# Cross-attention by pairs of batches: scores two pairs ahead of the transposes, turned sums taken up three pairs behind

### What is the reference?

```python
def _L1_xattn_ref(q_encodings, k_encodings, v_encodings, mask, W_q, b_q, ...):
    H = 16; DK = 8
    q = _split_heads(q_encodings @ W_q + b_q)     # 16 batches, 16 heads, 56 queries
    k = _split_heads(k_encodings @ W_k + b_k)     # 1,500 keys
    v = _split_heads(v_encodings @ W_v + b_v)
    scores = jnp.einsum('bhqd,bhkd->bhqk', q, k) / jnp.sqrt(jnp.float32(DK))
    scores = jnp.where(mask, jnp.float32(-1000000000.0), scores)
    attn = jax.nn.softmax(scores, axis=-1)
    ctx = jnp.einsum('bhqk,bhkd->bhqd', attn, v)
    ...
    return ctx @ W_o + b_o
```

### Which lines change?

TensorE makes the scores of pairs 0 and 1 before the first pass, and those of `u + 2` in pass `u`. VectorE takes up the sums of `u - 3` behind pair `u`, and the last three at the end. The same is done in the loop over further chunks. The number of operations is the same.

```diff
             def chunk(n):
                 pe.wait_ge(a_v, 4 * n + 4)
                 scores(n, 0)
+                scores(n, 1)
                 if first(n):
 
                     pe.matmul(PS[:, 6, :], C("zero")[0:1, :], C("ones")[0:1, 0:1].to_broadcast([1, 512]), start=True,
@@
                 for u in range(NT):
                     N = NT * n + u
-                    if u + 1 < NT:
-                        scores(n, u + 1)
+                    if u + 2 < NT:
+                        scores(n, u + 2)
                     if u >= 2:
                         turn(n, u - 2)
                     if u:
@@
                     dve.wait_ge(bo_ps, 1)
                     dve.scalar_tensor_tensor(X[:], PS[:, 7:8, 0:128].to_broadcast([128, NT, 128]), tg[:, 1:2], X[:],
                                              ALU.mult, ALU.add).then_inc(x_up, 1)
-                if u > 1:
-                    accumulate(0, u - 2)
+                if u > 2:
+                    accumulate(0, u - 3)
+            accumulate(0, NT - 3)
             accumulate(0, NT - 2)
             accumulate(0, NT - 1)
@@
-                        if u > 1:
-                            accumulate(n, u - 2)
+                        if u > 2:
+                            accumulate(n, u - 3)
+                    accumulate(n, NT - 3)
                     accumulate(n, NT - 2)
                     accumulate(n, NT - 1)
```

### What did one profiled run look like?

The page is one execution under the profiler, slowest core; times in us unless marked ns, Lnnn a source line. Parts: engine busy times, 40 slices in busy tenths (PEclk is TensorE's granted clock), DMA queues, the critical chain, the costliest instruction groups (busy, mean ns, idle before and its releaser), DMA issues.

```text
span 555.8 us, 7106 instructions
## 1 busy us (share of the span) xinstructions
PE 380.7 (69%) x2427; PEld 248.6 (45%) x2427; DVE 338.6 (61%) x979; ACT 212.8 (38%) x374; POOL 78.7 (14%) x88
## 2 busy tenths in 40 slices
PE   1696684888880330003996999965668646999996
PEld 0343232444430120001884677734557535666664
DVE  4542366999980688886941428587664255764553
ACT  3286364788871030000912433422555522322221
POOL 9000012344430000000000000004433300000000
PEclk9999695555555585555796899965887676999999
DMA  9989787433555533300009000000000000000001
GB/s 275 381 260 264 183 190 169 146 129 144 159 142 123 148 130 132 128 3 0 2 26 372 14 0 1 2 0 0 2 1 2 2 4 0 2 0 1 1 1 33
DMA packets 36024, 49.62 MB, mean 89 GB/s; under 512 B 4239, under 2 KB 33408, under 8 KB 35600
## 3 DMA queue, kind: packets, MB, share of 16 engines
q1 hardware_dynamic: 35984, 49.12, 29.5%
HBM read 37.94 MB, written 5.88 MB: 79 GB/s over the span
## 4 chain that ended last, share of the span: by engine, by line
PE 42%; DVE 32%; DMA 9%; SPq 5%; issue 5%; ACT 5%; POOL 3%; DVEq 0%; ACTq 0%; POOLq 0%
PE PS L606 10%; SPq L398 5%; PE PS L616 5%; DVE R L1039 4%; DVE mrow L1059 4%; PE PS L578 4%; DMA dist<-CA 4%; PE PS L774 4%; PE PS L776 4%; DVE mrow L1061 3%; PE PS L730 3%; DVE PS L1027 3%; PE PS L495 3%; POOL CA L447 3%; PE PS L502 2%
## 5 line engine op out<-in xcount | busy, mean ns | idle before, releaser
L1127 DVE SCALAR_TENSOR_TENSOR X<-PS,sm,X 128x128 f32<-128x128 f32 x128 | 36.0, 344 | 36.0 <-PE PS L606 35.7
L511 PEld LDWEIGHTS PS<-R,cst 128*128 128x128 f32 x138 | 33.1, 298 | 49.7 <-DVE R L1039 38.8
L436 POOL TENSOR_TENSOR diff<-R 128x188 f32<-128x188 f32 x70 | 34.8, 498 | 115.4 <-DVE PS L1032 114.0
L511 PE MATMUL PS<-R,cst 128*128 128x1 f32 x138 | 38.7, 349 | 16.0 <-DVE R L1039 8.7
L1039 DVE TENSOR_TENSOR_SCAN R<-PS,R 128x188 f32<-128x188 f32 x70 | 42.2, 603 | 5.9 <-ACT R L817 5.8
L447 POOL TENSOR_TENSOR CA<-CA,mrun 112x2000 f32<-112x2000 f32 x8 | 28.2, 3528 | 118.6 <-DVE mrun L1213 118.6
L495 PE MATMUL PS<-CA,cst 128*64 128x376 f32 x128 | 29.3, 539 | 21.5 <-ACT CA L804 12.6
L564 PE MATMUL PS<-HS,cst 128*128 128x456 f32 x4 | 3.4, 1007 | 58.1 <-DVE HS L1071 58.1
L1018 DVE TENSOR_SCALAR CA<-PS,st 128x376 f32<-128x376 f32 x32 | 19.3, 609 | 37.2 <-PE PS L502 25.2
L964 ACT ACTIVATE CA<-PS 128x448 f32<-128x448 f32 x32 | 17.4, 543 | 56.4 <-PE PS L776 53.2
L730 PE MATMUL PS<-cst,CA 112*125 112x112 f32 x128 | 25.3, 368 | 19.8 <-ACT CA L929 19.1
(11 more groups left out here) (178 smaller groups left out, 759.5 us busy)
## 6 DMA issues: line engine op xcount, KB each, us to landing
VM<-in_ctxT SPq DMA_DIRECT2D x8, 752.0 KB, 10.0
CA<-in_ctx SPq DMA_DIRECT2D x1, 6000.0 KB
R<-in_ctx SPq DMA_DIRECT2D x1, 6000.0 KB
dist<-CA SPq DMA_DIRECT2D x32, 165.4 KB
R<-dist SPq DMA_DIRECT2D x7, 661.5 KB, 9.2
VM<-R SPq DMA_DIRECT2D x56, 82.2 KB, 2.2
CA<-in_ctxT SPq DMA_DIRECT2D x4, 752.0 KB, 11.5
VM<-in_ctxT SPq DMA_DIRECT2D x4, 744.0 KB, 8.5
```

What stands on the lines that cost most here:

```text
L436: pool.tensor_tensor(slot(diff[:, (t - 1) // 2 % 3], t - 1), Rv[:, t - 1, 1:SW], Rv[:, t - 1, 0:BR], ALU.subtract).then_inc(v_g, 1)
L511: pe.matmul(PS[:, 7, t:t + 1], C("shift"), Rv[:, t, BR:BR + 1], start=True, stop=True).then_inc(w_shift, 1)
L1127: ins = dve.scalar_tensor_tensor(X[:, 4 * th + t, :], PS[:, 6 + th, 128 * t:128 * t + 128], cf[:, 4 * th + t, e:e + 1], X[:, 4 * th + t, : ...
```

### What were the times without the change?

| What | Value |
|---|---|
| median of 3 runs | 557.46 us (555.48 to 559.64) |
| profiled execution | 557.62 us, span 555.8 us |
| busy share of the span | PE 69%, DVE 61%, ACT 38%, POOL 14% |
| chain that ended last, by engine | PE 42%, DVE 32%, DMA 9%, ACT 5%, POOL 3% |
| the eight pairs in the span | first scores at 372.78 us, last sums taken up at 449.64 us |
| one pair: VectorE | minimum 2.23 us, maximum 2.24 us, sums taken up 0.44 us |
| one pair: GpSimd, ScalarE | subtraction 3.53 us; exp 1.87 us, each of four copies 0.54 us or less, copy of the products 0.54 us |
| TensorE's output bias (L711, L713) | 374.58 to 376.93 us |
| TensorE's granted clock, 375 to 445 us, in five equal slices | 0.5, 0.8, 0.8, 0.7, 0.6 |

### Did it help?

The edit saved 3.1% of the run time.

The changed kernel takes 539.62 us (median of 4 runs, 538.63 to 542.36) against 557.3 us before: ratio 0.9688, 95% interval 0.9635 to 0.9742, 17.7 us less.

A forecast was written before the change was run, and what follows sets the result against it. A two-pair loop, no engine, bounded the kernel at 8.47 us a pair; afterwards TensorE with ScalarE, 5.4 to 5.5. Followed pair by pair, the pairs end 16 us earlier, with nothing after changed: 541.5 us, range 537 to 547.

The forecast's parts named there:

- The loop before: Eight-pair stage before the change: no engine limits; a two-pair loop recurs after 16.93 us, 8.47 a pair, TensorE idling 4.58.
- Three pairs in the chain: Scores through transposes: three pairs share a chain of about 15.1 us, so 5.0 us a pair.
- The new limit: Longest round after the change: TensorE with ScalarE, transposes, scores, turn, products and gaps making 5.4 to 5.5 us a pair.
- The clock: TensorE in the pairs: still at the low clock for the first pairs, counted against the gain.
- The strongest way to a slower kernel: TensorE stays at the low level: blocks grow about 1.7, a round takes 9 us, about 564 us; slower given 0.03.
- The later start: Start of the pairs: output bias computed behind the second scores, so VectorE's second minimum comes about 2.5 us later.
- The rest of the kernel: Eight pairs end near 434 us of the span instead of 449.9, 16 us less; nothing after them changes.

### Why was the prediction right?

The time measured is 539.62 us, forecast 541.5 us. The main cause is the order of the scores, with the taking up of the sums moved along with it: the chain of a pair (scores, minimum, maximum, subtraction, exp, transposes) is now shared by three pairs in flight and no longer by two. Two pairs took 16.93 us before and take 10.55 us after; the stage of eight pairs went from 77.22 to 60.53 us.

- *The loop before.* I read a loop over two pairs, in which no engine is the limit, off 16.93 us between subtractions and 4.58 us of idle TensorE. Confirmed: with the order unchanged, and TensorE's idle time filled with transposes of a constant so that its clock stayed at 1.00, two pairs still took 14.62 us. With the sums taken up later but the scores where they were, two pairs took 15.4 to 16.8 us and the kernel 555.5 us.
- *Three pairs in the chain.* Forecast 15.1 us for three pairs, so that the chain is no longer the limit. Shown in the trace after: a pair's subtraction begins at 407.59 us and takes 3.53, so it ends at 411.12, and its exp begins at 412.36. The chain has 1.24 us to spare. The 15.1 us took the transposes at the low level of the clock (3.84 us) and the scores at the high one (1.12 us); with transposes of 2.45 us the same sum gives some 13.7 us, so the chain had more room than was forecast. The chain does not set the round, so the forecast time did not hang on that.
- *The new limit.* Forecast: TensorE with ScalarE, 5.4 to 5.5 us a pair. Measured 5.27 to 5.28: TensorE waits 0.22 and 0.20 us a pair for ScalarE, ScalarE 0.78 and 0.34 us for TensorE, VectorE 0.42 and GpSimd 1.7 to 2.3 us.
- *Both halves.* The forecast priced the change as a whole. The halves do not add up: the later sums alone gave 0.28%; the earlier scores alone, which needed the turn (TensorE's transposes of the sums, ahead of their taking up) moved in front of them as well, lost 1.74%; together they gain 3.1%. Each engine runs its list in order, so a taking up that waits for a late turn holds back the minimum behind it, and that minimum the next scores. The Trainium skill says the same of the queues (PSUM — Partial Sum Buffer, "Engine vs sequencer instructions"): those of ScalarE, VectorE and GpSimd are strictly first in, first out, and matmuls run in program order. The trace agrees: with the scores and the turn moved, the minimum started right behind the taking up, and TensorE idled 2.68 us for it. That kernel also waited 1.07 us a pair for the turn, so not all of its loss is the missing half.
- *The clock.* I counted it as a danger; it was also a part of the gain, which the forecast held without saying so, since its round was added up from durations at the high level. TensorE ran at 1.00 of 2.4 GHz from 389 to 417 us after the change, against 0.87 before (the table of before has the two slices as 0.8, cut off and not rounded), and 0.80 over the loop of two pairs. Keeping it at 1.00 in the old order took 2.31 us off two pairs; the new order, at that clock, took the other 4.07 of 6.38. What the order alone would give at a low clock was not measured; the forecast's estimate for it was a slower kernel. The strongest way to a slower kernel, all pairs at the low level, did not come. The Trainium skill says that the loop nest decides whether matmuls stay at the high level (TensorE: Matmul & The Clock Gate, "Loop structure matters more than you think"); the trace agrees, with 0.74 over the stage before and 0.84 after.
- *The later start.* Forecast 2.5 us for the second minimum. It began 2.0 us later (383.11 against 381.12 us). With the output bias put back ahead of the second scores, it began 2.05 us earlier, counted from the first minimum, but the third pair's transposes only 0.8 us: most of the later start is made good by then.
- *The rest of the kernel.* Forecast: pairs end near 434 us, nothing after them changes. They ended at 433.25; what follows took 107.25 us instead of 105.86 in the one execution compared. The same code took 105.82 to 107.25 us in six traces, at 0.89 to 0.88 of the full clock, so the difference is no sign of the change. The 16 us forecast for the pairs were 16.7 us in that trace, and the medians of the whole kernel lie 17.7 us apart; the part above 16.7 lies within the spread of executions.

### What carries over to other kernels?

When no engine is full and gaps recur every second unit of work, count the units that share the chain and find which issue in which queue ties them; of the three buffers here only two were ever filled at a time, because TensorE's order let no third pair start (before the change the third minimum starts at 390.51 us, behind the first pair's transposes, which end at 389.38). Work made earlier on one engine can need what is released behind it moved too, or the two queues hold each other up: here one half alone gave 0.28%, and the other, with the reordering that it needed, cost 1.74%. Part of the gain of closing gaps on TensorE is its clock, and a copy of the old kernel whose idle time on TensorE is filled with work that nobody reads tells that part from the rest: 2.31 of 6.38 us here.

### What did the runs show of the hardware that was not expected?

TensorE fell to the low level behind short gaps. At the end of the changed kernel it idled 1.07 us before the turn at 417.80 and again at 423.07, and the second turn took 1.05 us and the products behind it 1.70, instead of 0.65 and 0.96. Windows of that kernel show the granted clock, third figure from the end, ahead of that second gap, behind it and after it had risen again:

```profile
417.21:423.07 5.86, 3.79 (x52) 3.01 (x52) 1.30 (x2) 4.74 (x9) 3.53 (x1) 1.00 0.01 1
423.07:426.80 3.73, 3.73 (x42) 2.94 (x43) 0.44 (x1) 1.71 (x1) 0.00 (x0) 0.54 0.02 4
426.80:433.25 6.45, 3.74 (x52) 2.71 (x51) 0.89 (x3) 2.94 (x6) 0.00 (x0) 1.00 0.02 4
```

In the old order with TensorE's idle time filled, it fell behind a gap of 1.35 us near the end (the clock was 0.50 from 431.5 to 445 us), and a gap of 1.35 us one round before had left it at 1.00. With the scores and the turn moved and the sums left, gaps of 1.07 and 2.68 us in a round left the clock at 0.65 and 0.74 over two pairs. I had looked for it only behind gaps of over 4 us. The changed kernel with the output bias first had the same gaps of 1.07 us at its end and stayed at the high level (1.00 from 417 to 431 us), so the size of the gap alone does not tell.
